# Two local attentions and two feed-forwards: from four programs to one, with the stream in SBUF

**Profiler page.** The page is one execution under the profiler, slowest core; times in us unless marked ns, Lnnn a source line. Parts: engine busy times, 40 slices in busy tenths (PEclk is TensorE's granted clock), DMA queues, the critical chain, the costliest instruction groups (busy, mean ns, idle before and its releaser), DMA issues. The chain is left out here.

```text
span 2720.4 us, 41520 instructions
## 1 busy us (share of the span) xinstructions
PE 2093.4 (77%) x13856; PEld 1210.4 (44%) x13856; DVE 1931.6 (71%) x4608; ACT 1262.2 (46%) x2770; POOL 647.9 (24%) x575
## 2 busy tenths in 40 slices
PE   4777777677388888884980756999996689999966
PEld 1233333232244444442430524666664456666644
DVE  5999999999356666651214676888883478888746
ACT  3455444452033343331433105777772267877721
POOL 1222332222002112111441132333320033333211
PEclk8888888888599899895995878999998989999988
DMA  7000000000100000002414021000001100000020
GB/s 245 0 4 4 4 4 0 4 4 4 50 3 15 13 13 17 13 15 60 151 54 141 16 74 32 13 13 13 13 7 54 55 5 13 9 13 13 7 85 24
DMA packets 108419, 86.91 MB, mean 32 GB/s; under 512 B 13060, under 2 KB 93199, under 8 KB 107984
## 3 DMA queue, kind: packets, MB, share of 16 engines
q1 hardware_dynamic: 104112, 76.21, 9.3%
q0 software_dynamic: 4096, 8.06, 0.9%
HBM read 44.46 MB, written 40.15 MB: 31 GB/s over the span
## 5 line engine op out<-in xcount | busy, mean ns | idle before, releaser
L451 PE MATMUL m_ps_y_ps<-m_prod,m_ident 128*128 128x512 f32 x512 | 287.3, 692 | 20.9 <-DVE m_yg L718 20.9
L702 DVE TENSOR_TENSOR_SCAN m_hs<-m_da,m_bu 128x1024 f32<-128x1024 f32 x128 | 297.9, 2368 | 0.2
L1339 DVE TENSOR_REDUCE a_mpad<-a_ps_s 128x4 f32<-128x1024 f32 x128 | 156.9, 1226 | 165.6 <-PE a_ps_s L981 165.6
L1215 ACT ACTIVATE a_pt<-a_ps_s 128x1024 f32<-128x1024 f32 x128 | 131.1, 1024 | 281.2 <-PE a_ps_s L989 269.1
L362 POOL TENSOR_TENSOR m_bu<-m_dtu,m_bsb 128x1024 f32<-128x1024 f32 x64 | 151.3, 2363 | 451.9 <-ACT m_bsb L567 238.2
L981 PE MATMUL a_ps_s<-a_kT,a_qT 32*128 32x256 f32 x1024 | 198.0, 463 | 71.7 <-DVE a_mpad L1339 65.7
L2557 ACT ACTIVATE l_pe<-l_ps_s,l_nbias,l_qs 128x192 f32<-128x192 f32 (+1 forms) x512 | 244.9, 488 | 12.0 <-DVE l_nbias L2694 9.8
L2389 PE MATMUL l_ps_s<-l_kT,l_qT 128*128 128x192 f32 (+1 forms) x1024 | 221.6, 322 | 0.0
L989 PE MATMUL a_ps_s<-a_qT,a_kT 32*128 32x256 f32 x1024 | 195.8, 461 | 2.7 <-ACT a_pt L1215 2.6
L2389 PEld LDWEIGHTS l_ps_s<-l_kT,l_qT 128*128 128x128 f32 x1024 | 155.2, 192 | 51.6 <-issue 40.4
L576 ACT ACTIVATE m_da<-m_dt,m_a_neg 128x510 f32<-128x510 f32 x256 | 166.0, 713 | 13.2 <-DVE m_hs L702 12.6
(11 more groups left out here) (316 smaller groups left out, 4873.2 us busy)
## 6 DMA issues: line engine op xcount, KB each, us to landing
slots<-m_void SPq DMA_DIRECT2D x16, 516.0 KB, 6.6
e_xs<-slots SPq DMA_DIRECT2D x16, 258.0 KB
ys<-m_void SPq DMA_DIRECT2D x8, 512.0 KB, 6.8
e_w<-in_w SPq DMA_DIRECT2D x16, 256.0 KB, 3.5
e_yy<-ys SPq DMA_DIRECT2D x16, 256.0 KB, 5.2
l_rt<-r SPq DMA_DIRECT2D x32, 128.0 KB, 2.3
r<-l_ro SPq DMA_DIRECT2D x32, 128.0 KB, 1.8
f_rt<-r SPq DMA_DIRECT2D x16, 256.0 KB, 2.8
```

What stands on the lines that cost most here:

```text
L451: last = pe.matmul(y_ps[h][:, :], ident[:, :], prod[s % 2][:, h, :], start=(s == 0), stop=False)
L702: dve.tensor_tensor_scan(hs[s % 2][:, :, :].rearrange("p h t -> p (h t)"), da[s % 4][:, :, :, :].rearrange("p h q t -> p (h q t)"), bu[s % ...
L1339: dve.tensor_reduce(dst, s1[:, :, :], AX.X, ALU.max, negate=True).then_inc(max_rd, 1)
```

**Timings so far.**

| | us |
|---|---|
| median of 3 runs | 2722.61 (2721.64 to 2723.12) |
| the profiled execution | 2722.16 |
| its span | 2720.4 |
| windows: last store issued | 1625.29 |
| attention 0: first PE instruction to last residual | 1640.60 to 2050.26 |
| feed-forward 0: first `hidden` to last group's result | 2071.97 to 2160.83 |
| attention 1: first PE instruction to last residual | 2174.81 to 2584.88 |
| feed-forward 1: first `hidden` to last group's result | 2607.87 to 2715.72 |

**Computes.**

```python
h = shift_token(x)                      # second half of the channels from the token before
q, k, v = split(h @ wqkv)               # 8 heads of 64
q, k = rotary_xpos(l2norm(q) * qs, l2norm(k) * ksc)
x = x + local_attention(q, k, v) @ wo   # windows of 64, each sees the one before it
h = shift_token(x)
h = layer_norm(h) * lg + lb
a, g = split(h @ w1 + b1)
x = x + (a * gelu(g)) @ w2 + b2
```

**Patch.**

`phase_local` takes the place of the four phases, n being the layer. `LocalWeights` owns SBUF for the weights of both layers, for the stream `r` (all 4096 tokens) and for x3; the windows' SP loads all 25 weights behind its own loads, and reads back each group of r0 and x3 once it is stored. Attention and feed-forward update the stream in place; r1 to r3 are gone. PSUM is shared: a feed-forward uses the attention's banks.

The heads move. `shifted` of group 0 is in step 5 of an attention's last unit, `gather` too, the norm's statistics in step 6; the norm's scaling stands ahead of the last `divide` on DVE, `transposes` ahead of the last `weigh` on PE, `affine` ahead of the last copy on ACT. The attention's last `output` and `residual` move into group 0 behind two `hidden`. The next attention's first `transpose_r` and `shift` go into group 6 of feed-forward 0, its projections, rotaries, squares and `scale_k` for c 0 into group 7, and group 7's own `back` and `finish` into the head for c 1, where both rotaries now come before both sums of squares. Layer 1's tables are scaled after the residual of attention 0. One `clear_semaphores` with 109 semaphores ends the program.

```diff
-def phase_windows(nc, w, x2_dram, x3_dram, r_dram):
+def phase_windows(nc, w, x2_dram, x3_dram, r_dram, t):
...
+                t.load(sp)
                 for g in range(NG):
...
                     sp.dma_start(rv[g], ro[p][:, :, :]).then_inc(x_out[p], 16)
+                    if g > 0:
+                        sp.wait_ge(x_out[1 - p], 32 * ((g - 1) // 2 + 1))
+                        t.fetch(sp, g - 1, r_dram, x3_dram)
                 for p in range(2):
                     sp.wait_ge(x_out[p], 32 * NG // 2)
+                t.fetch(sp, NG - 1, r_dram, x3_dram)
...
+    def load(self, sp):
+        for dst, src in self.sources:
+            sp.dma_start(dst[:], src).then_inc(self.arrived, 16)
+
+    def fetch(self, sp, g, r_dram, x3_dram):
+        at_least(sp, self.r_in[g % 2], 16 * (g // 2))
+        for sem, dst, src in ((self.r_in[g % 2], self.r, r_dram), (self.x3_in, self.x3, x3_dram)):
+            rows_ = src[4 * g * P:4 * (g + 1) * P, :].rearrange("(b c p) n -> p b c n", c=2, p=P)
+            sp.dma_start(dst[:, 2 * g:2 * g + 2, :, :], rows_).then_inc(sem, 16)
...
             def _(pe):
...
+                        if u == 5 and last == 2:
+                            shifted(n, 0)
...
+                def feed(n, g):
+                    last = g == NG - 1
+                    for k in range(2 * NF):
+                        hidden(n, g, k)
+                        if k == 1:
+                            if g == 0:
+                                output(n, NB - 1, 1)
+                            if not last:
+                                shifted(n, g + 1)
+                            elif n == 0:
+                                project(1, 0, 0, Q)
+                                project(1, 0, 0, K)
+                                project_v(1, 0, 0)
+                        if k == 3 and g > 0:
+                            back(n, g - 1)
+                    if not last:
+                        transposes(n, g + 1)
...
+                for n in range(2):
+                    turn_q(n, 0, 0)
+                    turn_k(n, 0, 0)
+                    pe.wait_ge(at[n].v_sb, 1)
+                    project_v(n, 0, 1)
+                    project(n, 0, 1, Q)
+                    project(n, 0, 1, K)
+                    pe.wait_ge(at[n].v_sb, 2)
+                    transpose_r(n, 1)
+                    if n == 1:
+                        back(0, NG - 1)
+                    turn_q(n, 0, 1)
...
+                    transpose_p(n, NB - 1, U - 1)
+                    weigh(n, NB - 1, U - 2)
+                    transposes(n, 0)
+                    weigh(n, NB - 1, U - 1)
+                    pe.wait_ge(at[n].res_rd, NCH * (NB - 1) + 1)
+                    for g in range(NG):
+                        feed(n, g)
+                        if n == 0 and g == NG - 2:
+                            transpose_r(1, 0)
+                back(1, NG - 1)
...
             def _(act):
...
+                    p_copy(n, NB - 1, U - 1)
+                    affine(n, 0)
+                    o_copy(n, NB - 1, 1)
+                    for g in range(NG):
+                        last = g == NG - 1
+                        gelu(n, g, 0)
+                        if not last:
+                            gather(n, g + 1)
+                        gelu(n, g, 1)
+                        if last and n == 0:
+                            square(1, 0, 0, Q)
+                            square(1, 0, 0, K)
+                            v_copy(1, 0, 0)
+                        gelu(n, g, 2)
...
             def _(dve):
...
+                for n in range(2):
+                    for x in (Q, K):
+                        rotary(n, 0, 1, x)
+                        rotary_sum(n, 0, 1, x)
+                    if n == 1:
+                        finish(0, NG - 1)
+                    for x in (Q, K):
+                        square_sums(n, 0, 1, x)
...
+                    norm_apply(n, 0)
+                    divide(n, NB - 1, U - 1)
+                    for c in range(NCH):
+                        residual(n, NB - 1, c)
+                    if n == 0:
+                        scale_tables(1)
+                    else:
+                        dve.wait_ge(t.x3_in, 16 * NG)
+                    for g in range(NG):
+                        last = g == NG - 1
+                        gated(n, g, 0)
+                        if not last:
+                            norm_stats(n, g + 1)
+                            norm_apply(n, g + 1)
+                        elif n == 0:
+                            for x in (Q, K):
+                                rotary(1, 0, 0, x)
+                                rotary_sum(1, 0, 0, x)
+                        gated(n, g, 1)
+                        if g > 0:
+                            finish(n, g - 1)
+                        if last and n == 0:
+                            for x in (Q, K):
+                                square_sums(1, 0, 0, x)
+                        gated(n, g, 2)
+                        if last and n == 0:
+                            scale_k(1, 0, 0)
+                finish(1, NG - 1)
```

More of the change, by code:

```diff
@@ L2298, in turn @@
[L2298 to L2308, removed]
+                for g in range(NG):
+                    sp.wait_ge(ff[1].ro_rd, g + 1)
+                    sp.dma_start(ov[g], ro[g % 2][:, :, :]).then_inc(out_s[g % 2], 16)
@@ L2505, in _, with shifted @@
-                weigh(NB - 1, 3, U - 1)
-                pe.wait_ge(ro_rd, NCH * (NB - 1) + 1)
-                output(NB - 1, 1)
+                                pe.wait_ge(l.res_rd, NCH * b)
+                            output(n, b, 0)
+                def shifted(n, g):
+                    f = ff[n]
+                    pe.wait_ge(at[n].res_rd, 4 * (g + 1))
+                    at_least(pe, f.h_rd, 2 * g)
+                    x = group(R, g)
+                    for c in range(FC):
+                        last = pe.matmul(sh_ps[:, c * HC:(c + 1) * HC], down[:, :], x[:, c, HC:], start=True, stop=(c % 2 == 0))
+                        if c % 2:
+                            last = pe.matmul(sh_ps[:, c * HC:(c + 1) * HC], carry[:, :], x[:, c - 1, HC:], start=False, stop=True)
+                    last.then_inc(f.sh_mm, 1)
@@ new lines, in transposes, with hidden @@
+                def transposes(n, g):
+                    f = ff[n]
+                    pe.wait_ge(f.hn_rd, g + 1)
+                    at_least(pe, f.fT_sb, g)
+                    for c in range(FC):
+                        last = pe.transpose(ft_ps[:, c * P:(c + 1) * P], hn[:, c, :], ident[:, :])
+                    last.then_inc(f.t_mm, 1)
+                def hidden(n, g, k):
+                    f, p, i, part = ff[n], g % 2, k // 2, k % 2
+                    if k == 0:
+                        pe.wait_ge(f.fT_sb, g + 1)
+                    at_least(pe, f.gl_rd if part == 0 else f.hid_rd, NF * g + i - 1)
+                    pe.matmul(h_ps[2 * part + (p + i) % 2][:, :], t.w1[n][:, (1 - part) * NF + i, :], fT[p][:, :],
+                              start=True, stop=True).then_inc(f.h_mm, 1)
@@ new lines, in back @@
+                def back(n, g):
+                    f, p = ff[n], g % 2
+                    pe.wait_ge(f.hid_rd, NF * (g + 1))
+                    at_least(pe, f.ob_rd, g)
+                    for c in range(FC):
+                        for i in range(NF):
+                            last = pe.matmul(o_ps[:, c * P:(c + 1) * P], hid[p][:, i, c * P:(c + 1) * P], t.w2[n][:, i, :],
+                                             start=(i == 0), stop=(i == NF - 1))
+                    last.then_inc(f.o_mm, 1)
@@ L2569, in o_copy @@
[L2569 to L2577 removed]
+                                             bias=nbias[:, u % 2, h:h + 1], scale=qs[b % 2][:, c, head:head + 1],
@@ new lines, in gather, with affine @@
+                def gather(n, g):
+                    f = ff[n]
+                    act.wait_ge(f.sh_mm, g + 1)
+                    at_least(act, f.hn_rd, g)
+                    nc.scalar.copy(h[:, :, HC:], sh_ps[:, 0:FC * HC].rearrange("p (c n) -> p c n", c=FC)).then_inc(f.h_rd, 1)
+                    nc.scalar.copy(h[:, :, 0:HC], group(R, g)[:, :, 0:HC]).then_inc(f.h_rd, 1)
+                def affine(n, g):
+                    f = ff[n]
+                    act.wait_ge(f.t_mm, g + 1)
+                    at_least(act, f.h_mm, 2 * NF * (g - 1))
+                    nc.scalar.activation(fT[g % 2][:, :], ft_ps[:, :], ACT.Identity, bias=t.lb[n][:, 0:1],
+                                         scale=t.lg[n][:, 0:1]).then_inc(f.fT_sb, 1)
@@ new lines, in gelu @@
+                def gelu(n, g, i):
+                    f, p = ff[n], g % 2
+                    act.wait_ge(f.h_mm, 2 * NF * g + 2 * i + 1)
+                    at_least(act, f.hid_rd, NF * (g - 2) + i + 1)
+                    nc.scalar.activation(gl[p][:, i, :], h_ps[(p + i) % 2][:, :], ACT.Gelu,
```

(5 more changed lines are left out.)

940 lines of the change are left out of this document (391 added, 549 removed).

**Outcome.** Run time went down by 2.2%.

| | kernel before | changed kernel |
|---|---|---|
| median of 8 runs, us | 2722.13 | 2661.31 |
| lowest to highest | 2719.30 to 2725.26 | 2657.36 to 2666.38 |
| profiled execution (span) | 2722.16 (2720.4) | 2662.84 (2661.0) |

The ratio is 0.9777 (95% interval 0.9766 to 0.9787): 2.2% faster. The forecast was 2661.0 us, range 2647 to 2678.

What follows compares the result with a forecast made beforehand. PE was taken to bound attention's steady state and, through its own queue, the feed-forward; the gain lay between loops. Terms -2.75 + 0.5 - 21.3 - 21.5 - 22.6 + 6.0 = -61.65 gave 2661 us, range 2647 to 2678.

Steps and rivals of the forecast that it cites:

- Start: Windows to attention 0: the tables' wait for their load goes, two fetch issues come; -2.75 us (0 to -4).
- the cover of 12 us: In the windows, 25 weight loads take some 12 us of SP's queue, hidden under its 60.1 us wait for x3.
- Head of attention 0: For c 1, POOL's two powers run in series and scale_k comes 1.35 us later, partly absorbed; +0.5 us (0 to 1.35).
- Attention 0 to feed-forward 0: At this boundary, feed-forward 0's head moves into attention 0's last unit; -21.3 us (-19 to -23).
- The tail's 2.7: Attention 0's last unit: shifted and the norm's statistics make the last divide start later, the tail 2.7 us longer.
- The table loads: Gelu's load (1.28 us) lies under two hidden; by the skill's page, attention 1's head would make the sum 2 us poorer.
- Feed-forward 0 to attention 1: Attention 1's head runs beside group 7, up to its second maximum; -21.5 us (-19 to -24).
- Attention 1 to feed-forward 1: Same as the first boundary, with no tables to scale; -22.6 us (-20 to -24.5).
- The end: After the last store, 109 semaphore clears where 23 were, 0.07 us each, unhidden; +6.0 us (5.7 to 6.2).
- a changed period: Sign of being wrong: a loop's period changes; feed-forward periods of 10.74 us and the steady units were to stay unchanged.
- some 3 us either way: Unknown beside the terms: where PE's clock falls in feed-forward 1 and in the heads, some 3 us either way.
- The rival *slower: PE's clock stays low in attention 1, some 22 us more per unit, about 3000 us for all sixteen; chance 0.02.

Runs made afterwards that it cites:

- the second profile: The changed kernel profiled once more with nothing changed; ratio 0.9780 of the kernel before.
- the experiment: Feed-forward 1's head put back in series behind attention 1's last residual, against the changed kernel; ratio 0.9828 of the kernel before, that stretch 32.07 us instead of 23.14.

**Why the prediction was right, and where it was not.**

**Start.** Predicted -2.75, measured -2.76. The wait for the tables is gone, and the cover of 12 us that the forecast named cost 12.6 when the loads came behind it.

**Head of attention 0.** Predicted +0.5, measured +1.11. The step itself came out at 0.34: DVE's wait for the next maximum took up most of the 1.35, as the forecast had it. The other 0.77 is PE's clock, up later than in the kernel before, which the sum had at nothing.

**Attention 0 to feed-forward 0.** Predicted -21.3, measured -21.99. The tail's 2.7 was 2.45, step 6's 1.3 was 1.36, and from `hidden` to the second affine it takes 9.4 where 9.5 was forecast. None of the work counted as hidden lengthened the stretch. DVE's order and PE's clock were as forecast here: from step 4's maximum into group 0 the granted clock is 1.00:

```profile
2037.00:2057.00 20.00, 18.74 (x132) 13.28 (x132) 11.42 (x51) 13.07 (x33) 1.74 (x2) 1.00 0.00 1
```

**The table loads.** The Trainium skill (ScalarE: Activation LUTs, "What ACT_TABLE_LOAD costs") puts a switch of sets at 2.66 us; by the forecast's estimate from it the sum would have been 2 us poorer. The rows decide otherwise here: the load takes 1.28 us, the Gelu starts 0.01 behind its end, and no load stands between Gelus and squares.

**Feed-forward 0 to attention 1.** Predicted -21.5, measured -22.36 and, in the second profile, -21.2. From the first `hidden` of group 7 (2126.18) the landmarks come at 15.1, 19.9, 29.9 and 31.8 us, forecast at 15.8, 20.4, 30.4 and 32.5. PE's idle time of nearly 5 us is there, with the low clock.

**Attention 1 to feed-forward 1.** Predicted -22.6, measured -22.91. Its parts, 14.0 for the drain and 8.9 for the overlap, are shown by the experiment.

**The end.** Predicted +6.0, measured +6.31: the 109 clears take 7.9 us, not 7.6.

**What failed** is the sentence "Both loops keep their order of instructions, so I leave their pace as it is". The order did keep its pace where the clock was up: feed-forward 0's periods are 10.74 us but one, of 12.40, and feed-forward 1's stretch stays at 97.6. But the forecast had named a changed period as a sign of being wrong, and the term that it put at nothing came out at +4.7 in the profiled execution: low stretches of PE's clock fall into the work behind a head, 2.16 us in attention 0, 1.66 in feed-forward 0, 0.88 in attention 1. The second profile has neither of the first two, and has 1.73 in attention 1's instead. Over the twelve profiles of the changed kernel and its variants the three stretches are on average 0.7, 1.1 and 1.4 us longer than in the one profile of the kernel before, and attention 1's is longer in every one (371.15 to 372.92 against 370.39). So the term is some 3 us, if that one profile is typical, which was not tried. The forecast's "some 3 us either way" was the place for it, yet only for feed-forward 1 and the heads. That the median came out within 0.3 us of the forecast is luck: in the profiled execution 5.6 us were lost in terms that the forecast had smaller or at nothing, the boundaries gave 1.9 more than counted, and the 1.4 of the phases ahead are chance; the runs themselves spread over 9 us.

The opening also said that PE's own queue sets the pace "inside a feed-forward". That holds for feed-forward 0, whose rows it named. In feed-forward 1 it is DVE's queue with its waits for POOL: the gate moved ahead of one of them brought 11.57 to 10.74.

The rival *slower*, PE's clock staying low in attention 1, did not come: the table of stretches of the changed kernel shows a granted clock of 0.95 over attention 1's head, and 1.00 over 350 us of its steady work and across its end into feed-forward 1:

```profile
2170.00:2520.00 350.00, 337.07 (x2384) 237.53 (x2383) 307.55 (x922) 278.32 (x804) 109.09 (x116) 1.00 0.01 1
2125.35:2157.99 32.64, 23.89 (x114) 15.41 (x112) 18.72 (x35) 12.39 (x24) 7.58 (x8) 0.95 0.00 1
2530.00:2543.00 13.00, 11.51 (x101) 8.72 (x99) 8.00 (x37) 9.00 (x26) 1.01 (x1) 1.00 0.01 2
```

**What to carry to other kernels.**

Where phases meet, count two things apart: what drains, loads and clears cost, and what the next head costs in series; at the two boundaries tried they were 14 to 15 and 6 to 9 us. A head laid beside another chain costs that chain only those of its instructions that stand ahead of a result it waits for: follow the in-order queue, instruction by instruction, to the next gate. After a merge, look at what one-off work has grown (109 clears) and at queues that wait ahead of someone else's input: here they gave 7.2 and 13.2 us.

**What was unexpected in the hardware.**

- The same kernel has low stretches of PE's clock in different places from one profile to the next, worth 0.9 to 2.2 us each. The Trainium skill (TensorE: Matmul & The Clock Gate, Part 1: The HAM clock gate) says that the number of a kernel's slow matmuls varies by run; the 64.46 and 66.12 us of one piece of code agree.
- Filling one idle stretch of PE with matmuls gave 1.6 us in place, and 0.8 to 1.3 of it were lost again behind it.
- Clears of whole ranges of semaphores take 0.07 to 0.33 us each, and single ones come every 0.07 us, so a range costs at most a few single ones.
- Behind 25 loads in a row the last is seen by DVE 4.1 us after its issue has ended.
